# Moving a weight split and an expert product from a serial search into the attention sequences

**Profile.** The page is one execution under the profiler, slowest core; times in us unless marked ns, Lnnn a source line. Parts: engine busy times, 40 slices in busy tenths (PEclk is TensorE's granted clock), DMA queues, the critical chain, the costliest instruction groups (busy, mean ns, idle before and its releaser), DMA issues. The chain is left out here.

```text
span 511.4 us, 8334 instructions
## 1 busy us (share of the span) xinstructions
PE 402.9 (79%) x2849; PEld 308.7 (60%) x2863; DVE 397.1 (78%) x1197; ACT 192.5 (38%) x389; POOL 165.9 (32%) x234
## 2 busy tenths in 40 slices
PE   3655879888888664676744858699999999999992
PEld 1334656566666443333223646588888888888882
DVE  1589899999997433799986798778788778778775
ACT  2224756756765562100002516433123233223220
POOL 8000222332332431356612223203333433433332
PEclk9989999999998896556555989759899999999998
DMA  6910000000000000000000000000000100100101
GB/s 205 284 43 3 4 2 3 4 3 3 4 2 3 3 0 1 1 0 1 1 0 1 1 1 0 1 1 0 3 1 0 43 1 1 42 0 7 37 0 41
DMA packets 10472, 9.60 MB, mean 19 GB/s; under 512 B 1984, under 2 KB 9408, under 8 KB 10432
## 3 DMA queue, kind: packets, MB, share of 16 engines
q1 hardware_dynamic: 10432, 9.08, 5.9%
HBM read 6.79 MB, written 2.10 MB: 17 GB/s over the span
## 5 line engine op out<-in xcount | busy, mean ns | idle before, releaser
L952 POOL TENSOR_TENSOR act_lo<-act_in,act_hi 128x256 fp32r<-128x256 f32 x72 | 51.8, 741 | 101.4 <-PE dn L1330 52.6
L431 DVE TENSOR_REDUCE mx<-abank 128x2 f32<-128x512 f32 (+1 forms) x96 | 65.4, 686 | 5.5 <-PE abank L588 3.8
L282 POOL TENSOR_SCALAR_AFFINE_SELECT probs<-probs 128x1024 f32<-128x1024 f32 x32 | 35.3, 1104 | 103.4 <-ACT probs L349 103.4
L349 ACT ACTIVATE probs<-bbank 128x512 f32<-128x512 f32 x96 | 56.9, 604 | 24.8 <-PE bbank L602 24.5
L1330 PE MATMUL mm<-hT_hi,w_hi 128*128 128x512 f32 x144 | 59.0, 410 | 0.0
L1330 PE MATMUL mm<-hT_hi,w_lo 128*128 128x512 f32 x144 | 58.2, 404 | 0.0
L1330 PE MATMUL mm<-hT_lo,w_hi 128*128 128x512 f32 x144 | 58.2, 404 | 0.0
L1261 DVE SCALAR_TENSOR_TENSOR x<-dn,w,x 128x256 f32<-128x256 f32 x128 | 53.1, 477 | 1.1 <-PE dn L1330 0.9
L1242 DVE SCALAR_TENSOR_TENSOR half<-half,mm 128x512 f32<-128x512 f32 x36 | 24.6, 685 | 29.6 <-ACT half L1026 29.5
L588 PE MATMUL abank<-kT,qT 128*128 128x128 bf16 (+1 forms) x256 | 39.2, 258 | 7.6 <-DVE qT L487 4.9
L1330 PE MATMUL dn<-w_hi,act_hi 128*128 128x256 f32 x144 | 40.4, 281 | 0.9 <-POOL act_lo L952 0.9
(11 more groups left out here) (185 smaller groups left out, 920.3 us busy)
## 6 DMA issues: line engine op xcount, KB each, us to landing
x<-in_L_attn_x SPq DMA_DIRECT2D x8, 256.0 KB, 4.9
out<-x SPq DMA_DIRECT2D x8, 256.0 KB, 2.3
w<-in_L_ffn_w_down SPq DMA_DIRECT2D x1, 1024.0 KB, 10.0
w_nat<-in_L_attn_W SPq DMA_DIRECT2D x1, 512.0 KB, 6.2
e0w<-in_L_ffn_expert_w SPq DMA_DIRECT2D x1, 256.0 KB, 5.2
qT<-nmT SPq DMA_DIRECT2D x16, 12.0 KB
e0b<-in_L_ffn_expert_b SPq DMA_DIRECT2D x1, 128.0 KB, 6.0
w<-in_L_ffn_sw_gate SPq DMA_DIRECT2D x1, 128.0 KB, 3.6
```

Source lines behind the costliest of these rows:

```text
L282: pool.affine_select(out=part, in_=part, compare_op=ALU.is_ge, fill=0.0, base=0, pattern=[[0, 8], [1, P]], channel_multiplier=-1).then_inc ...
L349: act.activation(probs[:, u, k % 6, :], bbank[n % 3][:, :], ACT.Exp, scale=SCALE).then_inc(b_exp, 1)
L431: dve.tensor_reduce(mx[:, t, par, pairs[0]:pairs[-1] + 1], abank[n % 2][:, :].rearrange("p (h s) -> p h s", h=len(pairs)), AX.X, ALU.max). ...
L952: pool.tensor_tensor(act_lo[:, i % 2, at].bitcast(F32R), act_in[:, i % 2, at], act_hi[:, i % 2, at], ALU.subtract).then_inc(lo_ok, 1)
```

**Timings so far.**

- median of 2 runs: 514.68 us (513.93 to 515.42)
- the profiled execution: 513.15 us, span 511.4 us
- TensorE, VectorE busy: 402.9 us (79%), 397.1 us (78%)
- ScalarE, GpSimd busy: 192.5 us (38%), 165.9 us (32%)
- mean granted TensorE clock: 0.879

**Task.**

```python
x = layernorm(x + attention(x))      # x: (8, 256, 256); 16 heads of size 8 on channels 0..127
x = layernorm(x + expert_choice(x))  # below
x = layernorm(x + gated_scan(x))     # sigmoid/tanh of x @ W.T + b, then a linear recurrence
x = rmsnorm_moe(x)                   # 8 experts top 2 and a shared one, silu(h@gate)*(h@up)@down
return layernorm(x_before + x)

def expert_choice(x, router_w, router_b, expert_w, expert_b):
    S = softmax(xf @ router_w + router_b)        # xf: 2048 x 256, S: 2048 x 16
    G, idx = top_k(S.T, 128)                     # each of 16 experts picks 128 tokens
    out = xf[idx] @ expert_w + expert_b          # one weight for all experts
    y = zeros_like(xf).at[idx].add(G[..., None] * out)
```

**Patch.** The weights of an expert are loaded one expert at a time into a buffer of two, and their high parts (ScalarE, slots 6, 7 and 8) and low parts (GpSimd) are made in attention, three rows of 256 columns in each of nine sequences. The product with `expert_w` is made in slot 8 of sequence s for batch s-3 into the `misc` banks, copied out by ScalarE, and the bias is added by GpSimd there. The low part of the scan weights `w1T` is made on GpSimd beside the search, from a copy that ScalarE takes. The search's rounds keep only the count and the update.

```diff
+Y_SLOT = 8
+SPLIT_SLOTS = (6, 7, 8)
 # attention, SyncE
+            def expert_in(e):
+                if e >= 2:
+                    sp.wait_ge(wlo_ok, 3 * (e - 1))
+                gate, up, down = (sw_gate, sw_up, sw_down) if e == 0 else (w_gate[e - 1], w_up[e - 1], w_down[e - 1])
+                sp.dma_start(w_in[:, e % 2, 0], gate.rearrange("(k p) f -> p k f", p=P)).then_inc(ld_e[e], 16)
...
 # attention, GpSimd, at the end of each sequence
+                for r in rows_of(s):
+                    weights_low(r)
...
+                if 0 <= s - 3 < NB:
+                    add_bias(s - 3)
 # attention, ScalarE
+            def y0_out(b, t):
+                act.wait_ge(y0_ps, TT * b + t + 1)
+                act.copy(y0[:, TT * b + t, :], misc[(Y0 + t) % 2][:, 0:C]).then_inc(y0_sb, 1)
+
+            def weights_high(r):
+                if r % 3 == 0:
+                    act.wait_ge(ld_e[r // 3], 48)
+                act.copy(weight_row(m.w_hi, r).bitcast(F32R), raw_row(r)).then_inc(whi_ok, 1)
...
+                    if k == Y_SLOT and has(Y0):
+                        for t in range(TT):
+                            y0_out(s - 3, t)
...
+                    if k in SPLIT_SLOTS:
+                        for r in rows_of(s)[SPLIT_SLOTS.index(k):SPLIT_SLOTS.index(k) + 1]:
+                            weights_high(r)
 # attention, TensorE
+            def y0_tile(b, t):
+                free_bank(b - ahead[Y0], Y0 + t)
+                if b == 0 and t == 0:
+                    pe.wait_ge(ld_later, 16 * N_LATER)
+                for k in range(2):
+                    mm = pe.matmul(misc[(Y0 + t) % 2][:, 0:C], xT[:, b % 2, k, t * P:(t + 1) * P], m.e0w[:, k, :],
+                                   start=(k == 0), stop=(k == 1))
+                mm.then_inc(y0_ps, 1)
 # the search, VectorE
-            for k in range(2):
-                dve.wait_ge(w1_sb, k + 1)
-                dve.tensor_tensor(w1T_lo[:, k, :].bitcast(F32R), mm[k][:, :], w1T_hi[:, k, :], ALU.subtract
-                                  ).then_inc(w1_low, 1)
...
-                if r < 3 * (E1 + 1):
-                    dve.tensor_copy(row(w_hi, r).bitcast(F32R), row(m.w, r)).then_inc(whi_ok, 1)
 # the search, TensorE
-                for k in range(2 * NT * r // BITS, 2 * NT * (r + 1) // BITS):
-                    y0_piece(k)
 # the search, GpSimd
-            for r in range(BITS):
-                if r < 3 * EX:
-                    pool.wait_ge(whi_ok, r + 1)
-                    pool.tensor_tensor(row(w_lo, r).bitcast(F32R), row(m.w, r), row(w_hi, r), ALU.subtract
-                                       ).then_inc(wlo_ok, 1)
-                for i in range(NT // 2 * r // BITS, NT // 2 * (r + 1) // BITS):
-                    add_bias(i)
+            for k in range(2):
+                pool.wait_ge(w1_sb, 2 * (k + 1))
+                pool.tensor_tensor(w1T_lo[:, k, :].bitcast(F32R), w1T[:, k, :], w1T_hi[:, k, :], ALU.subtract
+                                   ).then_inc(w1_low, 1)
```

More of the change, by code:

```diff
@@ L47 @@
 SOFTB_SLOT = 9
+Y_SLOT = 8
+SPLIT_SLOTS = (6, 7, 8)
+ROWS = 27
+N_LATER = 6
 FILL_SLOTS = (9, 10)
@@ L67 @@
 FIRST_EXPERT = 13
-MISC = 12
+MISC = 14
 def program(nc, x_in, Wq, Wk, Wv, r0_w, r0_b, e0_w, e0_b, W1, b1, rms_w, r1_w, w_gate, w_up, w_down,
@@ L79, in program @@
         m.x = keep("x", [P, NT, C])
-        m.xT = keep("xT", [P, 2, NB * T])
+        m.y0 = keep("y0", [P, NT, C])
         m.sg = keep("sg", [P, NT, E0])
@@ L92, in program, with weight_row @@
         m.r1w = keep("r1w", [P, 2, E1])
-        with nc.sbuf_tensor("w", [P, 3, E1 + 1, 2, FF], F32) as m.w:
-            attention(nc, m, x_in, Wq, Wk, Wv, r0_w, r0_b, e0_w, e0_b, W1, b1, rms_w, r1_w, w_gate, w_up, w_down,
-                      sw_gate, sw_up, sw_down)
+        m.r1_hi = keep("r1_hi", [P, 2, E1])
+        m.r1_lo = keep("r1_lo", [P, 2, E1])
+        m.w_lo = keep("w_lo", [P, 3, E1 + 1, 2, FF])
+        m.w_hi = keep("w_hi", [P, 3, E1 + 1, 2, FF])
+        attention(nc, m, x_in, Wq, Wk, Wv, r0_w, r0_b, e0_w, e0_b, W1, b1, rms_w, r1_w, w_gate, w_up, w_down,
+                  sw_gate, sw_up, sw_down)
         rest_of_layers(nc, m, out)
+def weight_row(weights, r):
+    return weights[:, r % 3, r // 3].rearrange("p k f -> p (k f)")
 class Kept:
@@ L107, in attention @@
     with ExitStack() as ctx:
-        x, xT, sg, ident, half_neg = m.x, m.xT, m.sg, m.ident, m.half_neg
+        x, sg, ident, half_neg, y0 = m.x, m.sg, m.ident, m.half_neg, m.y0
         def sb(name, shape, dt=F32):
@@ L128, in attention @@
         causal = sb("causal", [P, 4, P], BF16)
+        w_in = sb("w_in", [P, 2, 3, 2, FF])
         in_T = sb("in_T", [P, 2, T])
+        xT = sb("xT", [P, 2, 2, T])
         stacks = sb("stacks", [P, 2, 2, TT, NH, 64], BF16)
@@ L176, in attention @@
         ld_later, masks = sem("ld_later"), sem("masks")
+        ld_e = [sem(f"ld_e{e}") for e in range(E1 + 1)]
+        y0_ps, y0_sb, y0_ok = sem("y0_ps"), sem("y0_sb"), sem("y0_ok")
+        whi_ok, wlo_ok, r1_ok = sem("whi_ok"), sem("wlo_ok"), sem("r1_ok")
         def uses(s):
             return [0 <= s + ahead[n] < NB for n in range(MISC)]
-        NMT, QKV0, QKV1, FILL2, FILL3, XT, LG, OT0, OT1, FILL0, FILL1, INT = range(MISC)
-        ahead = {NMT: -1, QKV0: 1, QKV1: 1, FILL2: 0, FILL3: 0, XT: -3, LG: -3, OT0: -2, OT1: -2, FILL0: 1,
-                 FILL1: 1, INT: 2}
+        NMT, QKV0, QKV1, FILL2, FILL3, XT, LG, OT0, OT1, Y0, Y1, FILL0, FILL1, INT = range(MISC)
+        ahead = {NMT: -1, QKV0: 1, QKV1: 1, FILL2: 0, FILL3: 0, XT: -3, LG: -3, OT0: -2, OT1: -2, Y0: -3, Y1: -3,
+                 FILL0: 1, FILL1: 1, INT: 2}
         fills = [FILL0, FILL1, FILL2, FILL3]
@@ L190, in attention, with raw_row, rows_of @@
                    LG: (lg_in, 1, 1), FILL0: (q_sb, 8, 2), FILL1: (q_sb, 8, 4),
-                   FILL2: (q_sb, 8, 6), FILL3: (q_sb, 8, 8)}
+                   FILL2: (q_sb, 8, 6), FILL3: (q_sb, 8, 8), Y0: (y0_sb, 2, 1), Y1: (y0_sb, 2, 2)}
+        def raw_row(r):
+            return w_in[:, r // 3 % 2, r % 3].rearrange("p k f -> p (k f)")
+        def rows_of(s):
+            return range(max(3 * s - 3, 0), max(min(3 * s, ROWS), 0))
         def chunk(k):
@@ L219, in _ @@
                      (m.rms[:, :], rms_w.rearrange("(k p) -> p k", p=P)),
[L220 to L225, removed]
+                     (m.r1w[:, :, :], r1_w.rearrange("(k p) e -> p k e", p=P))]
             for dst, src in later:
                 sp.dma_start(dst, src, allow_slow_non_contiguous=True).then_inc(ld_later, 16)
+            def expert_in(e):
[3 more added lines that the diff above has]
+                sp.dma_start(w_in[:, e % 2, 0], gate.rearrange("(k p) f -> p k f", p=P)).then_inc(ld_e[e], 16)
+                sp.dma_start(w_in[:, e % 2, 1], up.rearrange("(k p) f -> p k f", p=P)).then_inc(ld_e[e], 16)
+                sp.dma_start(w_in[:, e % 2, 2], down.rearrange("f (k d) -> f k d", k=2)).then_inc(ld_e[e], 16)
+            expert_in(0)
             for b in range(NB):
@@ L234, in _ @@
                                  ).then_inc(nm_rows, 16)
-            sp.wait_ge(ld_later, 16 * len(later))
+                expert_in(b + 1)
+            sp.wait_ge(ld_later, 16 * N_LATER)
+            sp.wait_ge(ld_e[E1], 48)
         N_LDW = 16 * (3 + 2)
@@ L297, in scales, with weights_low, add_bias @@
                 pool.tensor_tensor(shift[:, :], mv[:, :, 0], rstd[:, :], ALU.mult).then_inc(ln_rs, 1)
+            def weights_low(r):
+                pool.wait_ge(whi_ok, r + 1)
+                pool.tensor_tensor(weight_row(m.w_lo, r).bitcast(F32R), raw_row(r), weight_row(m.w_hi, r), ALU.subtract
+                                   ).then_inc(wlo_ok, 1)
+            def add_bias(b):
+                pool.wait_ge(y0_sb, TT * (b + 1))
+                yv = y0[:, TT * b:TT * (b + 1), :]
+                pool.tensor_tensor(yv, yv, m.e0b[:, :].unsqueeze(1).to_broadcast([P, TT, C]), ALU.add
+                                   ).then_inc(y0_ok, 1)
             for s in range(-2, NB + 3):
@@ L311, in _ @@
                     cut(s - 1, 1, 0, 2)
+                for r in rows_of(s):
+                    weights_low(r)
+                if s == NB:
+                    pool.wait_ge(r1_ok, 1)
+                    pool.tensor_tensor(m.r1_lo[:, :, :].bitcast(F32R), m.r1w[:, :, :], m.r1_hi[:, :, :], ALU.subtract
+                                       ).then_inc(r1_ok, 1)
+                if 0 <= s - 3 < NB:
+                    add_bias(s - 3)
+            pool.wait_ge(y0_ok, NB)
+            pool.wait_ge(wlo_ok, ROWS)
+            pool.wait_ge(r1_ok, 2)
         N_CONST = 3
@@ L358, in xT_out @@
                 act.wait_ge(xT_ps, b + 1)
-                act.copy(xT[:, :, b * T:(b + 1) * T],
+                at_least(act, y0_ps, TT * (b - 1))
+                act.copy(xT[:, b % 2, :, :],
                          misc[XT % 2][:, :].rearrange("p (k t) -> p k t", k=2)).then_inc(xT_sb, 1)
+            def y0_out(b, t):
```

(30 more changed lines are left out.)

**Predicted.** The prediction took VectorE as the limit in attention, TensorE close behind, and VectorE alone in the search. About 18 us saved against about 19 us added gave 516 us, range 506 to 526.

**Outcome.** Change in run time: +3.8%.

The changed kernel takes 533.8 us (531.88 to 537.07) beside 514.68 us: a ratio of 1.0375, 95% interval 1.0343 to 1.0407, so 3.75% slower. The profiled execution has a span of 531.5 us where the kernel before had 511.4.

A forecast was written before the change was run, and what follows sets the result against it.

The forecast's parts named there:

- The gain: In the search: thirty rounds at 1.16 us instead of 1.70 save 16 us, start about 2 us sooner: -18 us.
- the step that failed: GpSimd's subtractions and bias, some 3.4 us a sequence in attention, stretch a VectorE operation now and then: 3 us in all.
- The product in the full sequences: In five full attention sequences VectorE idles about 1.7 us each while TensorE makes the product: 8.5 us.
- The emptying sequences: As attention empties: latency chains and ScalarE's copies ahead of the exponential, 4 us for two sequences; 3.5 us for the last.
- the last part: In the last emptying sequence, product, copy and bias follow the logits where the block had ended: 3.5 us more.
- the part ahead of it: Two emptying sequences before the last: latency chains, with ScalarE copying the product ahead of the router's exponential: 4 us.
- The rival of 529 us: TensorE and VectorE, both full, lengthen eight attention sequences by 4 us each: 529 us; chance of over 2% slower 0.22.

**Why the prediction was wrong.**

The forecast was 516 us, no change within noise, with 506 to 526 as the range; the kernel takes 533.8. The forecast set 19 us lost in attention against 18 us won in the search. Measured were 39.9 lost and 19.7 won.

- **The gain was right.** The 30 rounds of the search were put at 1.16 us, 16 us less in all, and its start 2 us earlier. Measured: 34.82 us for 30 rounds where there were 51.10, a start 2.3 us earlier, and 40.19 instead of 59.84 us from the search's input to the chosen shares, 19.7 less.
- **The main cause of the slowdown is that attention grows by 39.9 us, and the product is the larger part of it.** With the product alone moved attention is 23.3 us longer and the kernel takes 530.5 us; with the weight split alone moved, 511.9 us. The product alone frees only 7.5 us of the search, because the rounds stay long while the split is in them. Where GpSimd's work stands makes 16.5 us of the 39.9, as the step that failed shows; the two sums overlap, because the bias belongs to the product.
- **The product in the full sequences: right mechanism, right size for the wait.** It was put at 1.7 us of VectorE's waiting in each of five full sequences (those that hold the product and a new batch); the wait is 1.77 us in the trace. But the reason given, TensorE's time, is only about half of it: with half of the product left out the wait falls to 1.34 us. The rest, by an estimate from these two waits, is the order, in which the next scores stand behind a bank that VectorE must free first. Beside the wait a full sequence loses another 0.6 us to the product, in small VectorE operations that now meet GpSimd's bias and masking.
- **The step that failed is that GpSimd's subtractions and bias "will stretch a VectorE operation now and then: 3 us in all".** In a full sequence they come as one row of four operations at its end, just where VectorE runs five small operations that depend on one another (the chain on the negated maxima). Three of the five were held up, and the chain took 3.03 us instead of 1.07. Over the eight batches this chain alone lost 12.0 us (1.07, 1.93, 2.09, four times 3.03, and 3.31 us, where each was 1.07). TensorE waits for it in program order. In the emptying sequences, the last three, the same row stands ahead of the layer norm's scales. Held until later in the next sequence, the same work leaves the chain at 1.06 us, attention 16.5 us shorter, and the kernel at 517.0 us: 16.8 of the 17.8 us that separate the measured time from the forecast. It was priced as chance meetings; it was a meeting fixed by the program. That 517.0 lies beside the forecast of 516 is in part luck: even so attention is 23.4 us longer, where 19 had been put down for everything.
- **The emptying sequences were put at 7.5 us and cost 13.9 us** (33.68 to 47.53), 10.7 of it with the product alone. Cut where the last logits come, the last part was right, 3.7 us where 3.5 was forecast; the part ahead of it cost 10.1 where 4 was. The guess that ScalarE's copies ahead of the router's exponential held them up was not enough: with the exponential put first the kernel took 534.8 us, no better. GpSimd held the chain just as long: its last subtraction waits for a cast behind the same copies, and the bias follows it, ahead of the scales. With GpSimd's work put off and the exponential put first the kernel took 514.0 us, level with before.
- **The rival of 529 us came near for another reason.** It had TensorE and VectorE, both full, lengthen each of eight sequences by 4 us. A middle sequence did grow by 4.1 us, but neither engine was full: VectorE was busy 21.11 of 23.87 us, and what grew was a wait of 1.77 us and 1.96 us of held-up chain.
- **The losses do not add.** Split alone +10.1 us and product alone +23.3 us in attention make 33.4; together they cost 39.9. Of the 6.5 us between, some 0.94 us lie in each of the four middle sequences (23.87 us, where 19.73, 0.80 and 2.40 add up to 22.93). There the split's subtractions and the product's bias queue up on GpSimd: either alone lengthens the chain by 0.55 and 0.22 us, both together by 1.96. The rest lies in sequences that also ran at other granted clocks, and was not separated.

The row of the trace on which the collision rests has a rule behind it. The Trainium skill, "SBUF — State Buffer", section "Who interferes with whom", says that a VectorE instruction with two SBUF inputs contends with a GpSimd instruction that reads SBUF, that a copy, cast or tensor_scalar in a two-port mode contends with GpSimd too, and that whichever issues second blocks until the first has finished. The trace agrees: the small operations end with the GpSimd operation beside them (0.66 to 1.17 us instead of 0.18), while the maximum over PSUM beside the first subtraction keeps its 0.69 us.

What stays open: how much of the product's remaining cost would go if it were put into another slot was not tried. The granted clock is a rival for a part of the loss that no run separates. Two of the seven sequences of the changed kernel ran at 0.92 and 0.95, all seven at 1.00 with GpSimd's work put off; by an estimate from their lengths that is about 1.9 of the 16.5 us (25.26 less 23.87 us in the one; 21.35 less 19.83 in the other, less the 1.0 us that its chain grew). In the emptying the clock was 0.81 before, 0.71 after and 0.80 with the work put off.

**What to carry to other kernels.**

A serial stage with idle engines is a cheap home for side work, and a pipeline at 95% of one engine is a dear one: 19.7 us were won in the search and 39.9 lost in attention. Before work is moved onto an engine with time to spare, look at what stands behind it in that engine's program order, and at which small dependent operations of another engine run at that moment; the same GpSimd work made attention 16.5 us longer in one place than in another. When two orders hold the same chain, undoing one of them alone can show nothing: the exponential put first won nothing by itself, and 3.0 us once GpSimd's work was out of the way.

**What was not expected of the hardware.**

A chain of five operations of 0.18 us each lost 1.96 us to three GpSimd operations of 0.70 to 1.27 us: GpSimd issued its next one between two links, so that link after link was held. In one full sequence of the changed kernel (104.25 to 129.51 us) the granted clock was 0.95 and the sequence took 25.26 us; its neighbours, at 0.99 and 1.00, took 23.98 and 23.87. With the split alone the first of the seven sequences ran at 0.91 and took 19.54 us; in the whole change, which has the same work in that sequence, it ran at 1.00 and took 17.87. So some 1.7 of the 10.1 us that the split cost in attention may be the clock's. What made it fall there the traces do not show.
